# A new TensorE order and earlier operand loads in the row-group attention of a four-layer kernel

### What is the reference?

```python
# layer 0: 32 query heads of 8 columns, in groups of 4 that share a key/value head
sim = jnp.einsum('bghnc,bhsc->bghns', q, k)
attn = jax.nn.softmax(sim, axis=-1)
o = jnp.einsum('bghns,bhsc->bghnc', attn, v)
# layer 2: 16 heads of 16 columns
attn = jnp.einsum('gqd,gkd->gqk', q, k) * norm
attn = jax.nn.softmax(attn, axis=-1)
ctx = jnp.einsum('gqk,gkd->gqd', attn, v)
```

### What does the change do?

In the attention, TensorE's order of scores, maxima, turn and value steps is written out anew for both values of G. PT has four buffers in place of two, indexed by the running number of the step, and the exponentials of a step wait for the value step four before it. OT, which stood behind PT in borrowed memory, gets memory of its own. In the projection phase SyncE loads the operands of the first four units directly behind the store of batch 0, and then stores batch 1; the stores of batches 2 and 3 are issued in the attention, behind the loads of units 5 and 8.

```diff
--- before.py
+++ after.py
@@ -345,13 +345,13 @@
                 e.wait_ge(w_ready, n_split)
                 core.load_raw(e, next_raw)
                 if ahead is not None:
-                    for b in range(B - 1):
-                        e.wait_ge(fm_lo, (b + 1) * len(tiles))
-                        ahead.store(e, b)
-                        if b == 1:
-                            e.wait_ge(ahead.set, ahead.n_set)
-                            for u in range(4):
-                                ahead.load(e, u)
+                    e.wait_ge(fm_lo, len(tiles))
+                    ahead.store(e, 0)
+                    e.wait_ge(ahead.set, ahead.n_set)
+                    for u in range(4):
+                        ahead.load(e, u)
+                    e.wait_ge(fm_lo, 2 * len(tiles))
+                    ahead.store(e, 1)
 
             @block.gpsimd
             def _(e):
@@ -555,8 +555,8 @@
         return 0 <= u < NU
 
     with Phase(core, tag) as ph:
-        PT = core.lend(f"{tag}_PT", [P, 2, 4, S], F32, 0)
-        OT = core.lend(f"{tag}_OT", [P, 2, S], F32, 16384)
+        PT = core.lend(f"{tag}_PT", [P, 4, 4, S], F32, 0)
+        OT = ph.sb("OT", [P, 2, S])
         VA, MX = ops.VA, ops.MX
         RI = ph.sb("RI", [P, 4, 4])
         SM = ph.ps("SM", [P, 2, 2, S])
@@ -678,8 +678,8 @@
             n = u * n_st + 4 * s + a
             e.wait_ge(st_ready, n + 1)
             if a == 0:
-                need(e, pv_step, u * NS + s - 1)
-            e.activation(PT[:, s % 2, a, :], ST[:, n % 3, :], ACT.Exp).then_inc(exp_done, 1)
+                need(e, pv_step, u * NS + s - 3)
+            e.activation(PT[:, (u * NS + s) % 4, a, :], ST[:, n % 3, :], ACT.Exp).then_inc(exp_done, 1)
 
         def pe_pv(e, u, s):
             if not live(u):
@@ -692,7 +692,7 @@
                 j, v, kt = part(a, s)
                 va = VA[:, u % 4, kt, 0:32] if G == 4 else VA[:, u % 4, kt, 32 * j:32 * j + 32]
                 col = 2 * j + a // 2
-                mm = e.matmul(PV[32 * col:32 * col + 32, :], va, PT[:, s % 2, a, :], start=(s == 0), stop=(s == NS - 1),
+                mm = e.matmul(PV[32 * col:32 * col + 32, :], va, PT[:, (u * NS + s) % 4, a, :], start=(s == 0), stop=(s == NS - 1),
                               tile_position=(0, 32 * col))
             mm.then_inc(pv_step, 1)
 
@@ -704,10 +704,11 @@
             @block.sync
             def _(e):
                 core.load_raw(e, next_raw)
-                ops.store(e, B - 1)
                 for u in range(4, NU):
                     need(e, st_ready, (u - 3) * n_st)
                     ops.load(e, u)
+                    if u in (5, 8):
+                        ops.store(e, 2 if u == 5 else 3)
 
             @block.gpsimd
             def _(e):
@@ -754,19 +755,51 @@
             def _(e):
                 for u in range(-2, NU + 1):
                     if G == 4:
-                        between = [[4], [5], [6], [7], [8], ["turn"], [9], [10, 11]]
+                        pe_scores(e, u, 0, 0)
+                        pe_scores(e, u, 0, 1)
+                        pe_max(e, u + 1, 4)
+                        pe_scores(e, u, 0, 2)
+                        pe_max(e, u + 1, 5)
+                        pe_scores(e, u, 0, 3)
+                        pe_pv(e, u - 1, 3)
+                        pe_scores(e, u, 1, 0)
+                        pe_max(e, u + 1, 6)
+                        pe_scores(e, u, 1, 1)
+                        pe_max(e, u + 1, 7)
+                        pe_scores(e, u, 1, 2)
+                        pe_scores(e, u, 1, 3)
+                        pe_pv(e, u, 0)
+                        pe_max(e, u + 2, 0)
+                        pe_scores(e, u, 2, 0)
+                        pe_scores(e, u, 2, 1)
+                        pe_scores(e, u, 2, 2)
+                        pe_turn(e, u)
+                        pe_max(e, u + 2, 1)
+                        pe_scores(e, u, 2, 3)
+                        pe_scores(e, u, 3, 0)
+                        pe_pv(e, u, 1)
+                        pe_max(e, u + 2, 2)
+                        pe_scores(e, u, 3, 1)
+                        pe_scores(e, u, 3, 2)
+                        pe_scores(e, u, 3, 3)
+                        pe_max(e, u + 2, 3)
+                        pe_pv(e, u, 2)
                     else:
-                        between = [[2], [3], [4], ["turn", 5]]
-                    for s in range(NS):
-                        for half in range(2):
-                            for a in (2 * half, 2 * half + 1):
-                                pe_scores(e, u, s, a)
-                            for x in between[2 * s + half]:
-                                if x == "turn":
-                                    pe_turn(e, u)
-                                else:
-                                    pe_max(e, u + 1 + x // NM, x % NM)
-                        pe_pv(e, u if s else u - 1, s - 1 if s else NS - 1)
+                        pe_scores(e, u, 0, 0)
+                        pe_scores(e, u, 0, 1)
+                        pe_max(e, u + 1, 2)
+                        pe_scores(e, u, 0, 2)
+                        pe_scores(e, u, 0, 3)
+                        pe_max(e, u + 1, 3)
+                        pe_scores(e, u, 1, 0)
+                        pe_pv(e, u - 1, 1)
+                        pe_scores(e, u, 1, 1)
+                        pe_max(e, u + 2, 0)
+                        pe_scores(e, u, 1, 2)
+                        pe_scores(e, u, 1, 3)
+                        pe_turn(e, u)
+                        pe_pv(e, u, 0)
+                        pe_max(e, u + 2, 1)
 
 
 
```

### What does the profiler show before the change?

How to read it: one execution, slowest core, us unless ns; L and a number is a source line. 1 busy time by engine, 2 the same in 40 slices (tenths; PEclk the granted TensorE clock), 3 DMA queues, 4 the chain that set the end, 5 groups by cost and what they waited for, 6 DMA issues and landing times. The chain is left out here.

```text
span 2176.2 us, 27767 instructions
## 1 busy us (share of the span) xinstructions
PE 1815.2 (83%) x9270; PEld 1166.9 (54%) x9270; DVE 1509.1 (69%) x2508; ACT 885.7 (41%) x1972; POOL 331.0 (15%) x580
## 2 busy tenths in 40 slices
PE   5899999985978999899961679998897987738898
PEld 4333333334867866566640534444685665537786
DVE  3888888857657645666545459997545799986676
ACT  2466666664533422233321136665433332204321
POOL 0100000004121125200028020002224000005001
PEclk9799999997989989999985859999997989867899
DMA  6111111101000064121111431221000011011000
GB/s 222 59 37 30 30 30 36 31 24 52 1 8 1 30 252 172 57 63 60 60 54 53 157 131 59 59 59 49 18 1 6 3 17 20 8 34 57 6 15 20
DMA packets 95758, 113.25 MB, mean 52 GB/s; under 512 B 43905, under 2 KB 65921, under 8 KB 93698
## 3 DMA queue, kind: packets, MB, share of 16 engines
q1 hardware_dynamic: 91234, 98.69, 14.2%
q0 software_dynamic: 4384, 12.78, 1.8%
HBM read 70.18 MB, written 41.25 MB: 51 GB/s over the span
## 5 line engine op out<-in xcount | busy, mean ns | idle before, releaser
L616 DVE TENSOR_REDUCE l_MX_s<-l0a_SM 128x2 f32<-128x1024 f32 x256 | 302.7, 1224 | 68.9 <-PE l0a_SM L605 68.6
L682 ACT ACTIVATE l0a_PT<-l0a_ST 128x512 f32<-128x512 f32 x512 | 268.1, 604 | 156.0 <-PE l0a_ST L674 155.9
L674 PE MATMUL l0a_ST<-l_QA_s,l_KA_s 50*128 50x512 f32 x512 | 178.5, 477 | 28.4 <-ACT l0a_PT L682 28.4
L674 PEld LDWEIGHTS l0a_ST<-l_QA_s,l_KA_s 50*128 50x128 f32 x512 | 72.4, 187 | 197.1 <-ACT l0a_PT L682 137.1
L616 DVE TENSOR_REDUCE l2x_MX_s<-l2a_SM 128x2 f32<-128x1024 f32 x128 | 151.1, 1219 | 37.7 <-PE l2a_SM L605 36.0
L1739 PE MATMUL l3a_sc<-l3a_PRD_s,ident 128*128 128x256 f32 x512 | 138.1, 437 | 43.3 <-DVE l3a_PRD_s L1793 43.3
L682 ACT ACTIVATE l2a_PT<-l2a_ST 128x512 f32<-128x512 f32 x256 | 135.8, 606 | 88.7 <-PE l2a_ST L674 88.7
L605 PE MATMUL l0a_SM<-l_KA_s,l_QA_s 48*128 48x512 f32 x512 | 138.0, 446 | 17.7 <-DVE l_MX_s L616 9.7
L1739 PEld LDWEIGHTS l3a_sc<-l3a_PRD_s,ident 128*128 128x128 f32 x512 | 112.6, 223 | 65.9 <-DVE l3a_PRD_s L1793 46.7
L1350 PE MATMUL l1e_UG<-l1e_wall_s,l1e_XTb_s 128*128 x312 | 140.4, 592 | 0.0
L695 PE MATMUL l0a_PV<-l0a_PT,l_VA_s 128*32 128x512 f32 x1024 | 138.1, 612 | 0.1
(11 more groups left out here) (482 smaller groups left out, 4277.5 us busy)
## 6 DMA issues: line engine op xcount, KB each, us to landing
l1e_wall_s<-l_w SPq DMA_DIRECT2D x8, 1536.0 KB, 19.8
l_QA_s<-l_Qs SPq DMA_DIRECT2D x64, 96.0 KB, 2.3
l_KA_s<-l_Ks SPq DMA_DIRECT2D x128, 48.0 KB
l2x_QA_s<-l_Qs SPq DMA_DIRECT2D x64, 96.0 KB, 2.5
l2x_KA_s<-l_Ks SPq DMA_DIRECT2D x64, 96.0 KB, 2.5
l_gathered<-l1e_zero_s SPq DMA_DIRECT2D x1, 4992.0 KB, 18.2
l1e_Xg_s<-l_gathered SPq DMA_DIRECT2D x39, 128.0 KB, 2.1
l_results<-l1e_Yb_s SPq DMA_DIRECT2D x39, 128.0 KB, 1.7
```

The lines of the kernel that those rows point to most:

```text
L616: e.tensor_reduce(to, SM[:, number["max", u, i] % 2], AXX, ALU.max).then_inc(mx_done, 1)
L674: e.matmul(ST[:, n % 3, :], KA[rows, u % 4, v, kt * P:(kt + 1) * P], QA[rows, u % 4, :], start=True, stop=True, tile_position=(GROUP * j, ...
L682: e.activation(PT[:, s % 2, a, :], ST[:, n % 3, :], ACT.Exp).then_inc(exp_done, 1)
```

### How fast was the old version?

| | |
|---|---|
| median of three runs | 2177.15 us (2164.39 to 2179.46) |
| profiled execution, its own time | 2177.43 us |
| its span in the profile | 2176.2 us |
| TensorE busy, whole span | 1815.2 us (83%) |
| VectorE busy, whole span | 1509.1 us (69%) |
| ScalarE busy, whole span | 885.7 us (41%) |
| layer 0 attention, first to last start of a score matmul | 69.3 to 478.4 us |
| layer 2 attention, first to last start of a score matmul | 1270.2 to 1496.9 us |
| granted TensorE clock, 48 to 82 us | 0.51 |
| granted TensorE clock, 82 to 478.4 us | 1.00 |

### What was expected?

The prediction took VectorE as nearest to full in the first attention, its work of about 10.4 us per unit the floor. Gains of 43 + 4 + 4 + 12 = 63 us took 2177 to about 2114 us, range 2088 to 2146.

### What happened to the run time?

Run time went down by 3.2%.

The kernel takes 2101.69 us with the change (median of four runs, 2100.65 to 2105.42) against 2171.28 us before: ratio 0.9675, 95% interval 0.9642 to 0.9708, 70 us less. The two profiled executions differ by 76.3 us (spans 2176.2 and 2099.9 us), and the starts and ends of the rows of the two traces divide that as follows. An attention is counted from its first max to its last write of O (from start to start on VectorE).

A forecast was written before the change was run, and what follows sets the result against it.

The forecast's parts named there:

- 43 + 4 + 4 + 12 = 63 us: Gains forecast: 43 us layer 0 attention, 4 us layer 2 attention, 4 and 12 us earlier attention starts in layers 0 and 2.
- The first step that failed: Layer 0 attention: VectorE is nearest to full; about three quarters of its 57.7 us waiting for max matmuls come back.
- The term's size: Layer 0 attention: 43 us back from VectorE's 57.7 us of waits in front of the maxima.
- the wait in front of L635: Layer 0 attention: none of this VectorE wait comes back, since the turn keeps its order of operations.
- the part of not holding ScalarE: Attention: four PT buffers in place of two, so that ScalarE isn't held; no size given.
- Its floor of about 10.4 us: Layer 0 attention: VectorE's work of about 10.4 us per unit stays the floor, as no arithmetic is removed.
- The starts: Attentions of layers 0 and 2 begin earlier because batch 2's store moves into the attention: 4 and 12 us.
- The 2 us taken off each: Starts of both attentions: about 2 us lost each, as loads wait for batch 0's store to land with no other store issued.
- the other wrong step: Layers 0 and 2: moving batch 2's store into the attention frees 6.0 and 13.8 us; no cost inside the attention was counted.
- The layer 2 attention was to gain 4 us: Layer 2 attention: maxima wait only 13.0 us in all, VectorE is nearly saturated already, so 4 us.
- The strongest way to no gain: Attention: a max waiting for its buffer blocks scores, ScalarE starves, 31 units grow half a microsecond each; about 2177 us.

### Why was the prediction right in its time and wrong in a step?

The main cause of the measured 70 us (2171.28 to 2101.69 us, ratio 0.9675) is TensorE's new order in the layer 0 attention, with the two more PT buffers: the attention fell from 427.5 to 374.4 us, and with TensorE's order and the PT buffers alone, SyncE's part put back, the kernel takes 0.9691 of the time before. The predicted 2114 us and its range of 2088 to 2146 us held the time; the sum behind it, 43 + 4 + 4 + 12 = 63 us, held term by term only in part.

In each unit TensorE runs one list: scores, which ScalarE turns into exponentials, maxima, which VectorE reduces, the turn (transposes of the reduced maxima) and four value steps (products of exponentials and values).

The first step that failed is what limits the unit. The prediction took VectorE for the engine nearest to full and counted its waits in front of the maxima, 57.7 us, as time of which three quarters come back when maxima stand earlier. From 79 to 478 us, where it read these waits, the rows show TensorE busy for 365.7 us and VectorE for 320.5 us, though the end of a matmul is modelled. As a sum the term came near, since over the whole attention these waits fell by 48.0 us, from 68.9 to 20.9 us. But they do not go by moving maxima alone. With one max moved directly behind the turn, the longest of these waits, 0.89 us in each unit, was closed, and the kernel took 1.0008 of the time before: a wait of 1.33 us had appeared in front of the next max. With only the maxima of a unit's first half moved earlier these waits shrank by 18.2 us, the wait in front of the subtraction behind the turn (L635) grew by 13.5 us, and the attention fell by 4.1 us.

What sets the unit before is TensorE's list, run in order, with TensorE's own waits for the engines that it feeds. The prediction named this list, but put no price on its waits. The stretch from the value step behind the turn to the next value step took 3.51 us, because the fourth score waited for the exponential of the first and the last max waited for VectorE, with the value step behind both. One score taken across the value step, and a max across to the turn, make it 2.14 us, and the stretch that took them in stayed at 3.6 us. TensorE's waits for exponentials fell from 28.4 to 0.7 us over the attention. With the unit's second half alone reordered (and four PT buffers) the attention fell by 38.2 us; which of the moves in that half carries how much was not separated. From 79 to 478 us before and from 72 to 418 us after, with the same number of matmuls (2222 and 2223), TensorE's idle time fell by 30.1 us and the time shown as busy by 22.9 us; how this second part divides is open.

The term's size was low, 43 us against 53.1 us. The prediction kept the wait in front of L635, since the turn's own operations keep their order; that wait fell from 9.0 to 1.8 us over the attention, because the turn now comes earlier, while VectorE still reduces the max ahead of it. It gave the PT buffers the part of not holding ScalarE, without a price; with two buffers the attention takes 11.7 us more. Its floor of about 10.4 us of VectorE's work in a unit divides 239 maxima by 31, but eight maxima make a unit: the same rows give about 9.5 us for these and 1.3 us for the other three operations, 10.8 us. The unit of 11.10 us after holds only 0.47 us of waits of VectorE (0.24 and 0.23 us), so little more can be gained there by order.

The starts came out near their size: 4 and 12 us predicted, 6.4 and 11.6 us in the traces. The 2 us taken off each for the loads' wait were not worked out from a row; against the 6.0 and 13.8 us that the moved stores free, layer 0 lost nothing and layer 2 lost 2.2 us. That the stores moved into the attention cost nothing there was the other wrong step, in layer 2. In layer 0 the attention takes 374.4 us with the moved stores and 375.4 us without. In layer 2 batch 2's store holds SyncE's queue for 13.8 us and the loads of the next units stand behind it; the layer 2 attention takes 236.0 us with the whole change and 225.0 us with the order alone. The waits for late loads are 6.4 of these 11.0 us, and the granted clock fell from 1.00 to 0.50 with each. The 11.0 us eat the start's gain, and SyncE's part alone comes to 0.9972 (0.994 to 1.0004).

The layer 2 attention was to gain 4 us, and with the whole change it gained 4.0 us, but by luck, as the difference of two larger numbers: 15.0 us from the order, 11.0 us back to the stores. Of the 15.0 us, 32 units of 6.73 us for 6.90 us make about 5 us. The rest goes with TensorE's clock, which rose some 20 us sooner after the first max; with layer 2's code untouched the same attention took 236.0 to 240.0 us in the traces, so that some 4 us of this part vary from run to run by themselves, as much as the net gain.

The strongest way to no gain that was named, a max that waits for its buffer and blocks the scores behind it, did not come about in layer 0, where TensorE's maxima waited 9.7 us for VectorE before and 4.5 us after. In layer 2 they waited 20.4 us in place of 2.7 us, but the scores' waits for exponentials fell from 12.1 to 1.1 us and the unit became shorter. What stopped TensorE there was the operand's load in the place of the buffer: it stood still twice for 6.4 us in all, scores included.

The Trainium skill, "TensorE: Matmul & The Clock Gate", section "Step-by-step: what each phase is for", states that the matmuls "stay in program order" and only weight loads are pulled ahead. The trace agrees: while a max of layer 2 waited 2.97 us for its operand, no score behind it ran. The Trainium skill, "Perfetto Trace Analysis", section "Optimization Strategy", advises to find the gaps on the engine that is being optimized and to make what blocks them start sooner. For VectorE's longest gap alone this brought nothing here (1.0008), because TensorE issued the same list in the same time; TensorE's own gaps, 28.4 us of waits for exponentials, went with the new order.

### What carries over to other kernels?

When one engine feeds two others in one in-order list, measure the list first: the time between two marks that recur (here the value steps) shows which stretch is long, and waits on the fed engines say only what is left over. Moving an item within the list pays when it takes a wait out of the list, as moving the turn ahead of a score, and a score across the value step, did (3.51 to 2.14 us, with the stretch ahead no longer than before); moving one max only to fill another engine's gap paid nothing (1.0008). A transfer moved off the start of a stage still holds its queue: put it where no load behind it is due, or it costs inside what it saved outside (11.0 of 11.6 us in layer 2 here; in layer 0, with 11.1 us to a unit, it cost nothing).

### What did the runs show of the hardware?

Issuing stores from SyncE holds its queue: batch 2's twelve stores of layer 2 took from 1212.58 to 1226.4 us, 1.15 us for one on average, about as before the change (1246.86 to 1260.7 us). A load away from the stores held the queue for 0.30 to 0.42 us, and its data landed 2.5 us after issue (median); the two loads of queries right behind the stores landed after 4.3 us. The Trainium skill, "DMA: Bandwidth & Descriptors", section "Issuing engines are not separate DMA queues", calls the time to initiate a DMA usually small beside the DMA itself. For the loads the trace agrees (0.42 of 2.5 us); for these stores it shows no landing, but their twelve issues together were long enough to make loads late.

TensorE's clock at the start of the layer 2 attention did not follow how busy TensorE was shown to be. Before (first max at 1262.5 us), the columns being stretch, busy time and count of TensorE, its weight loads, VectorE, ScalarE and GpSimd, granted clock, DMA share and GB/s:

```profile
1288.00:1296.00 8.00, 8.00 (x31) 2.79 (x24) 4.52 (x4) 3.60 (x8) 0.42 (x2) 0.50 0.00 0
1296.00:1304.00 8.00, 7.78 (x39) 3.32 (x39) 5.65 (x10) 3.42 (x8) 0.42 (x2) 0.74 0.17 51
```

And with the order alone (first max at 1207.9 us):

```profile
1210.00:1218.00 8.00, 6.22 (x23) 3.21 (x19) 7.65 (x7) 1.52 (x4) 7.20 (x1) 0.50 0.53 205
1218.00:1226.00 8.00, 7.79 (x38) 3.30 (x37) 6.21 (x7) 5.17 (x11) 0.00 (x0) 0.74 0.60 227
```

Before, the clock was still at its lower level, 1.2 GHz, 26 to 34 us after the first max, with TensorE busy 8.00 of 8.00 us; with the order alone it rose 10 to 18 us after it. In the first row's stretch VectorE is busy 4.52 of 8 us; from 1302 to 1326 us, at a clock of 1.00, it is busy 22.0 of 24 us. Inside the attention of layer 2, with the whole change, the clock fell from 1.00 to 0.50 at the end of TensorE's wait of 2.97 us for a load, at about 1233.8 us, and was at 1.00 again from 1238 us. What brings the rise at the start sooner was not settled by these runs.
